# Register loads of a group of expert tiles: aligned rows, no range checks, the first ones ahead of their waits

**Trace summary.** One profiled execution on the slowest core, in us unless ns is written; L12 is line 12 of the kernel. 1 busy time (PEld: TensorE's weight loads), 2 busy tenths in 40 slices (PEclk: granted clock), 3 DMA queues, 4 the chain that ended last, 5 costly groups with the idle time before them and its releaser, 6 DMA issues. The chain is left out here.

```text
span 2505.4 us, 34558 instructions
## 1 busy us (share of the span) xinstructions
PE 1896.1 (76%) x10658; PEld 1192.7 (48%) x10659; DVE 1573.6 (63%) x3251; ACT 839.6 (34%) x1771; POOL 773.1 (31%) x625
## 2 busy tenths in 40 slices
PE   0887998897997898799789799866444427777768
PEld 0544555454554554455445455442134326766743
DVE  3225696697588579579569758957655524554435
ACT  0342353343443344245334343321023313343420
POOL 0001143044033224214304403323437743443321
PEclk9778898999999999899899989977567668888889
DMA  4000000000000000000000000000034343333356
GB/s 124 1 1 9 1 1 9 10 1 9 10 1 1 18 1 1 18 1 1 9 10 1 9 10 1 1 9 0 0 108 165 131 145 101 119 116 112 110 205 235
DMA packets 77333, 113.61 MB, mean 45 GB/s; under 512 B 12089, under 2 KB 63997, under 8 KB 77056
## 3 DMA queue, kind: packets, MB, share of 16 engines
q1 hardware_dynamic: 60960, 72.83, 9.5%
q0 software_dynamic: 13056, 35.68, 3.8%
q10 hardware_dynamic: 3168, 3.15, 0.4%
HBM read 65.06 MB, written 48.64 MB: 45 GB/s over the span
## 5 line engine op out<-in xcount | busy, mean ns | idle before, releaser
L559 DVE TENSOR_TENSOR_SCAN s_buf<-r_work,kvb 128x512 f32<-128x512 f32 x256 | 351.8, 1377 | 0.0
L657 POOL TENSOR_TENSOR p_buf<-s_buf,r_work 128x512 f32<-128x512 f32 x128 | 151.6, 1185 | 481.8 <-DVE s_buf L559 474.6
L712 ACT ACTIVATE probs<-bank_s,nmx 128x256 f32<-128x256 f32 (+1 forms) x512 | 187.0, 451 | 109.8 <-DVE nmx L422 108.8
L657 POOL TENSOR_TENSOR r_work<-s_buf,r_work 128x512 f32<-128x512 f32 x128 | 157.9, 1236 | 199.8 <-DVE s_buf L559 199.8
L1578 POOL DMA_INDIRECT y_rows<-w_in_ys,m_y_idx x144 | 141.1, 980 | 225.7 <-ACT w_in_ys L1654 155.5
L622 POOL TENSOR_TENSOR rstd<-vare,mhalf 128x4 f32<-128x4 f32 x48 | 48.4, 1008 | 470.7 <-DVE vare L355 470.7
L548 DVE TENSOR_TENSOR kvb<-r_work,bank 128x512 f32<-128x512 f32 x256 | 174.7, 682 | 24.1 <-PE bank L1108 13.5
L730 ACT ACTIVATE pt<-bank_s 128x1024 f32<-128x1024 f32 (+1 forms) x128 | 117.6, 918 | 214.7 <-PE bank_s L990 214.7
L422 DVE TENSOR_REDUCE nmx<-bank_s 128x4 f32<-128x1024 f32 (+1 forms) x128 | 137.5, 1074 | 46.8 <-PE bank_s L940 46.4
L1107 PE MATMUL bank<-v_hi,sel_v 128*128 128x512 f32 x256 | 134.0, 523 | 26.0 <-DVE kvb L548 19.3
L1767 PE MATMUL mbank<-w_hi,m_xh 128*128 x288 | 94.0, 326 | 77.0 <-issue 75.8
(11 more groups left out here) (327 smaller groups left out, 4309.9 us busy)
## 6 DMA issues: line engine op xcount, KB each, us to landing
m_xs<-x_rows SPq DMA_DIRECT2D x146, 144.0 KB
w_lo<-y_rows SPq DMA_DIRECT2D x4, 2048.0 KB
w_hi<-y_rows SPq DMA_DIRECT2D x4, 2048.0 KB
w_in_ys<-in_w SPq DMA_DIRECT2D x17, 256.0 KB
x_new<-in_x SPq DMA_DIRECT2D x8, 512.0 KB, 3.3
x_after_rwkv<-x_b SPq DMA_DIRECT2D x8, 512.0 KB, 3.8
m_x_tok<-x_after_rwkv SPq DMA_DIRECT2D x6, 512.0 KB
m_x_tok<-x_after_rwkv ACTq DMA_DIRECT2D x6, 512.0 KB
```

Source lines behind the costliest of these rows:

```text
L559: V.tensor_tensor_scan(s_buf[:, n % 2, 1:S + 1], dec[:, n // HD, :], kvb[:, n % 2, :], 0.0, ALU.mult, ALU.add).then_inc(sem["state"], 1)
L657: G.tensor_tensor(p_slot(n), s_buf[:, n % 2, 0:S], rf[:, n // HD, :], ALU.mult).then_inc(sem["rs"], 1)
L712: ins = A(probs[:, n % 2, x, h * w:h * w + w], score_banks[n % 2][:, x, h * w:h * w + w], ACT.Exp, bias=nmx[:, n, 2 * x + h:2 * x + h + 1])
```

**Old kernel.**

| what | value |
| --- | --- |
| median of 3 runs | 2498.05 us |
| the profiled execution | 2507.26 us, span 2505.4 us |
| TensorE matmuls busy | 1896.1 us, 76% |
| VectorE busy | 1573.6 us, 63% |
| ScalarE busy | 839.6 us, 34% |
| GpSimd busy | 773.1 us, 31% |

**Reference program.**

```python
x = x + _layernorm(attention(_layernorm(x)))      # local window and latent tokens
x = x + _layernorm(ffn(_layernorm(x)))            # ternary weights
x = x + _layernorm(rwkv6(_layernorm(x)))
x = x + _layernorm(_L1_ffn_ref(_layernorm(x), ...))

def _L1_ffn_ref(x, ...):                          # 16 experts, INTER = 128, TOPK = 4
    scores = sigmoid(xt @ gate_w.T)
    _, idx = lax.top_k(scores + gate_b, TOPK)
    w = jnp.take_along_axis(scores, idx, axis=-1)
    w = w / jnp.sum(w, axis=-1, keepdims=True) * ROUTE_SCALE
    comb = zeros((T, N_EXPERTS)).at[jnp.arange(T)[:, None], idx].add(w)
    def expert_body(y, (w13_e, w2_e, c_e)):
        h = silu_and_mul(xt @ w13_e.T)
        return y + c_e[:, None] * (h @ w2_e.T)
    y = scan(expert_body) + silu_and_mul(xt @ w13_s.T) @ w2_s.T
```

**Modification.** The table's entries begin at column 4 in place of column 2 (LEAD), so every slice that is read starts at a multiple of four 4-byte entries; TensorE reads 12 entries for a group in place of 10. Loads carry a reason for skipping the run-time range check. SyncE reads the first group's blocks ahead of its waits for the scatter and the empty rows; VectorE and TensorE read the first group's entries before the first tiles are turned. In the loop the loads stay at the head of each pass.

```diff
+LEAD = 4
 def table_row(engine, row, cols, top_value):
-    return nc.values_load_multi_w_load_instructions(table[0:1, row, cols], [engine], min_val=0, max_val=top_value)[1]
+    return nc.values_load_multi_w_load_instructions(
+        table[0:1, row, cols], [engine], min_val=0, max_val=top_value,
+        skip_runtime_bounds_check_because="every entry of the table is clamped to this range where it is computed")[1]
...
             sp.dma_start(x_rows[N_ROWS:N_ROWS + P], xs[:, GROUP - 1, :]).then_inc(rows_empty, 16)
+            base = table_row(mybir.EngineType.SP, 1, slice(LEAD, LEAD + GROUP), N_ROWS // P)
             for par in range(2):
                 sp.wait_ge(rows_out[par], 16 * NT * TOPK * B // 2)
             sp.wait_ge(rows_empty, 16 * (NE + 1))
-            base = table_row(mybir.EngineType.SP, 1, slice(2, 2 + GROUP), N_ROWS // P)
...
             with sp.Fori(1, N_GROUPS) as g:
-                base = table_row(mybir.EngineType.SP, 1, bass.ds(g * GROUP + 2, GROUP), N_ROWS // P)
+                base = table_row(mybir.EngineType.SP, 1, bass.ds(g * GROUP + LEAD, GROUP), N_ROWS // P)
...
-                ins = V.tensor_copy(table[0:1, a, 2:2 + TILES], bank[5 + a][0:1, 0:TILES])
+                ins = V.tensor_copy(table[0:1, a, LEAD:LEAD + TILES], bank[5 + a][0:1, 0:TILES])
...
+            ve.wait_ge(list_ready, 1)
+            e = experts(slice(LEAD, LEAD + GROUP))
             low_x(0, 0)
             low_x(1, 1)
-            group(0, True)
+            group(0, True, e)
             with ve.Fori(1, N_GROUPS) as g:
-                group(g, False)
+                group(g, False, experts(bass.ds(g * GROUP + LEAD, GROUP)))
...
             def group(g, first, c):
-                c = table_row(mybir.EngineType.PE, 2, slice(0, GROUP + 2) if first else bass.ds(g * GROUP, GROUP + 2), (NE - 1) * WE)
                 for u in range(GROUP):
                     s = g * GROUP + u
-                    gate_up_s(s, u, c[u + 2])
+                    gate_up_s(s, u, c[u + LEAD])
...
-                        down_s(s - 2, g - (u < 2), (u - 2) % GROUP, c[u], not first or u > 3)
+                        down_s(s - 2, g - (u < 2), (u - 2) % GROUP, c[u + LEAD - 2], not first or u > 3)
...
             pe.wait_ge(sem["y_kept"], at(B, "y_kept", 0))
+            c = columns(slice(0, GROUP + LEAD))
             turn_s(0, 0, 0)
             turn_s(1, 0, 1)
-            group(0, True)
+            group(0, True, c)
             with pe.Fori(1, N_GROUPS) as g:
-                group(g, False)
+                group(g, False, columns(bass.ds(g * GROUP, GROUP + LEAD)))
```

More of the change, by code:

```diff
@@ L1507, in y_odd, with experts, group @@
                 V.tensor_copy(ys[:, u % Y_RING, :], bank[6 + u % 2][:, 0:D]).then_inc(sem["y_odd"], 1)
-            def group(g, first):
-                e = table_row(mybir.EngineType.DVE, 0, slice(2, 2 + GROUP) if first else bass.ds(g * GROUP + 2, GROUP), NE - 1)
+            def experts(cols):
+                return table_row(mybir.EngineType.DVE, 0, cols, NE - 1)
+            def group(g, first, e):
                 for u in range(GROUP):
@@ L1783, in down_s, with columns, group @@
                 ins.then_inc(sem["y_ps"], 1)
-            def group(g, first):
-                c = table_row(mybir.EngineType.PE, 2, slice(0, GROUP + 2) if first else bass.ds(g * GROUP, GROUP + 2), (NE - 1) * WE)
+            def columns(cols):
+                return table_row(mybir.EngineType.PE, 2, cols, (NE - 1) * WE)
+            def group(g, first, c):
                 for u in range(GROUP):
                     s = g * GROUP + u
-                    gate_up_s(s, u, c[u + 2])
+                    gate_up_s(s, u, c[u + LEAD])
                     if u or not first:
@@ L1798, in _ @@
             pe.wait_ge(sem["y_kept"], at(B, "y_kept", 0))
+            c = columns(slice(0, GROUP + LEAD))
             turn_s(0, 0, 0)
             turn_s(1, 0, 1)
-            group(0, True)
+            group(0, True, c)
             with pe.Fori(1, N_GROUPS) as g:
-                group(g, False)
-            c = table_row(mybir.EngineType.PE, 2, slice(TILES, TILES + 2), (NE - 1) * WE)
+                group(g, False, columns(bass.ds(g * GROUP, GROUP + LEAD)))
+            c = columns(slice(TILES, TILES + LEAD))
             turn_h(TILES - 1, GROUP - 1)
             for u in range(2):
-                down_s(TILES - 2 + u, N_GROUPS - 1, GROUP - 2 + u, c[u], True)
+                down_s(TILES - 2 + u, N_GROUPS - 1, GROUP - 2 + u, c[u + LEAD - 2], True)
             for b in range(B):
```

**Outcome.** The kernel now needs 3.2% less time.

The changed kernel took 2425.6 us (median of 8 runs, 2419.39 to 2429.24) against 2504.6 us (median of 8, 2498.04 to 2513.31) for the kernel before: a ratio of 0.968, 95% interval 0.966 to 0.9701; the medians lie 79 us apart. Stretches read from the two traces therefore add up to a little more than the timed gain.

What follows compares the result with a forecast made beforehand. The prediction took TensorE's idle time at group heads in the expert stage to bound the kernel. Pauses 45, clock 17 and head 11 us sum to 73 us, so 2498 - 73 = 2425 us, range 2388 to 2455.

Steps and rivals of the forecast that it cites:

- The bound: Expert stage: TensorE sets the pace; its 75.8 us idle before matmuls, about 4.2 us at each of 18 groups, lies on the path.
- The rival that it named: Group heads: the pause is mostly jump and fetch, the clock stays, only the head's gain is left; about 2489 us.
- What the pause gives back: TensorE's group boundaries: 1.7 us stays for the jump and three reads, 2.5 us goes, 18 times, 45 us.
- The clock: TensorE's matmuls behind each pause: a shorter pause regains 1 us per group from the lower clock level, 17 us.
- The head: Start of expert stage: SyncE's 11.5 us for 16 checked registers becomes 4, early tile addresses save 4; together 11 us.
- The prediction's remark that the scatter would be finished by then: Head of the stage: scattering rows should be finished by the time of the earlier stores and tile loads; no size given.
- VectorE did not become the limit: Group heads: VectorE loads its registers within TensorE's pause and gets quicker too, so it shouldn't become the new limit.

**Why the prediction was right, and where its terms were off.**

**The main cause.** The time was gained by taking the range checks off TensorE's register loads at the head of each group of eight tiles. With only the checks removed from the old kernel it took 0.9692 of its time, as the whole change did (0.968); with the checks put back on TensorE alone the changed kernel returned to 0.9983. With half of TensorE's checks back the kernel took 0.9818, and its loop gave up 41 of the 76 us it had gained.

**The bound was read rightly.** The prediction took the 75.8 us that TensorE idled before its gate-up matmuls, with "issue" as releaser, for the price of jump, loads and checks, and put it on the path. The pause follows the number of check instructions, two for each register: 1.06 us with none, 2.90 with 12, 4.56 with 24, so about 0.15 us a check. The rival that it named, a pause made of the jump and the fetch behind it, is excluded: only about 1.1 us are left for them, and most of that is the load of the registers, 0.85 us; the jump runs while the last matmuls of the group still do.

**What the pause gives back was sized too small.** The prediction left 1.7 us of a boundary and took 2.5 us away, 18 times, 45 us. Measured, 1.06 us stay and 3.2 go: 17 x (4.27 - 1.06) = 54.6 us, and 2.7 us more at the first group, whose idle time fell from 3.28 to 0.58 us: 57 us. The 1.7 us, put down to the jump and three reads, were not worked out from a row. The trace of the kernel before already had the parts: a single load of 1.13 us for all ten registers, which begins as the last matmul ends, and 2.9 us of checks.

**The clock was sized a little small.** It counted 1 us a group, 17 us. Without its pauses the loop before took 343.1 - 17 x 4.27 = 271 us, the changed one 266.8 - 17 x 1.06 = 249 us. These 22 us, 1.3 a group, came with the granted clock of the loop rising from 0.85 to 0.99; they are a difference of two traces, so other small bubbles are in them. With 12 checks the rest is 308 - 17 x 2.90 = 259 us at a clock of 0.89, so the loss of clock grows with the pause. The traces show the level: after a 4.26 us pause the second matmul took 0.41 us, the lower of the clock's two levels, and after a 1.06 us pause 0.28. The clock fell at each of the 17 pauses of 4.27 us, at 16 of the 17 of 2.90 us, and at none of 1.06 us. The Trainium skill, in "TensorE: Matmul & The Clock Gate", section "HAM oscillation — how this bites in real kernels", describes a loop whose idle stretch, there a wait for a DMA, sends every next tile off at the lower of two clocks; this case's traces agree, with 0.85 over the loop with the long pauses and 0.99 with the short ones.

**The head came out at nearly its sum, by other terms.** The prediction expected SyncE's reading of 16 row ends to shrink from 11.5 to 4 us and the tile addresses, read early, to save 4, together 11 us. It shrank to 1.40 us, 10.1 less, and the time from the last store's issue to the first tile load from 6.2 to 2.0. But the 16 stores of empty rows, begun earlier, took 14.24 us in place of 9.33, which gave 4.9 us back: 10.1 - 4.9 + 4.2 = 9.4 us. Not all of the 4.2 is owed to reading the tile addresses early, as the prediction had it: with only the checks removed and the addresses still read behind the waits, the time from the last store's issue to the first tile load was already 3.9 us. The prediction's remark that the scatter would be finished by then held for the tile loads, not for these stores. The Trainium skill, in "Trainium Kernel Development and Optimization", section "Key Constraints", says that DMAs issued from different engines share the same 16 DMA engines and interleave; the stores agree with that, at 0.89 us each beside the scatter against 0.58 largely behind it, and at 12.7 to 16.7 us for all 16 in the five traces without checks on SyncE against 8.1 and 9.3 in the two with them, though no run isolated it.

**VectorE did not become the limit**, as predicted: with its 16 checks a group put back alone its pause grew from 1.46 to 2.82 us and the time stayed at 0.9684 (0.9647 to 0.9721). It has some slack and not much: in that trace TensorE's waits for hf, the hidden values that VectorE makes, grew from 6.2 to 22.8 us and the loop from 267 to 275 us, which the timed runs (2428.27 against 2425.6 us) do not resolve. Nor did it read its registers wholly within TensorE's pause, as the prediction had it: in the kernel before, its load and checks ran from 2273.4 to 2277.6 us, 0.4 us past the pause that ended at 2277.19.

**The sum.** 57 + 22 + 9 = 88 us in the two traces, whose spans differ by 91; in the timed runs the gain is 79 us, where 73 were forecast. The forecast started from 2498 us, and the kernel before measured 2504.6 over the longer series, so that the predicted time, 2425 us, met 2425.6 this closely is luck: a start 6.6 us too low made up for a gain 6 us too small.

**What the alignment and the early loads are worth.** Against the kernel with only the checks removed, the full change shortens TensorE's pause by 0.32 us a group, 5.4 us over the loop in the traces and not resolved in the times. TensorE's slices start at the same column in both; its one load takes 1.16 us for 10 entries and 0.85 for 12. VectorE's slices have eight entries in both and were moved to a multiple of four; its load fell from 2.12 to 0.72 us, which its slack hid. The engines' loads follow closely on each other, so whether they also hold each other up stays open. The kernel with all checks put back, 1.0017, can't price the alignment, as TensorE checks two more registers in it.

**What to carry to other kernels.**

Where a loop reads addresses into registers at its head, the checks on these values are instructions of the engine that stands still meanwhile: count them, and look for an idle time with "issue" as releaser once per pass on the engine that sets the pace. Take checks away there first (by values that are clamped where they are made); on an engine with slack, as VectorE here, they cost nothing that the times resolve. For TensorE, add to a pause the matmuls behind it that run at the lower clock: here another 1.3 us on 3.2.

**What the runs showed of the hardware that was not expected.**

A check costs nearly the same on each engine, though the pauses suggest otherwise. At the boundary of 2277.19 us in the kernel before, the two check instructions of each register start about 0.28 us after those of the register ahead on TensorE and VectorE, and about 0.25 us on SyncE. VectorE's and SyncE's:

```profile
L1289 DVEq FUSED_REGOPS  x8: 183/183/190, 2275.4 to 2277.4; - x8
L1289 SPq FUSED_REGOPS  x8: 147/147/152, 2276.4 to 2278.2; - x8
```

VectorE's eight checked registers thus take 2.2 us, and its pause grew by only 1.36 us when they were put back, since part of the pause was there already: at 2113.81 us in the changed kernel VectorE goes on 1.2 us after its load has ended, when ScalarE's sg for the group's first tile has come. At the head of the stage SyncE's sixteen checked registers cost more, 10.1 us or 0.63 us each, as some of the instructions there took up to 0.70 us and SyncE stood still between others; no run shows why.

The name of a releaser can change without a new wait: the pause that was put down to "issue" at 4.26 us was put down to VectorE at 1.06 us, and it grew with TensorE's checks in between (2.90 us with 12 of them, at 14 of 17 boundaries as "issue").
